# Unread products of TensorE in its pauses, and the integers of the second group of x by ScalarE

## The chip, the core and the metric

The kernel runs on one core of a Trainium2 chip. The metric is the device time of one execution in microseconds (us); of several executions the median is taken. TensorE multiplies, VectorE, ScalarE and GpSimd do the elementwise work, SyncE issues most DMAs.

## What is computed

Four residual steps on x of 4 x 1024 x 256, in float32: a cross attention with one head over a context of 77 rows, a gated two-matrix block, a cross attention with 16 heads over the same context, and a feed-forward block with fake-quantised activations and weights. The change touches the end of the third step and the fourth:

```python
def _act_fake_quant(x, clip_factor):
    scale = jax.nn.sigmoid(clip_factor) * jnp.max(jnp.abs(x)) / QMAX
    return jnp.clip(_ste_round(x / scale), -QMAX - 1.0, QMAX) * scale
...
xq = _act_fake_quant(x, clip_x[0])
gate = jnp.einsum('bsh,ih->bsi', xq, _weight_fake_quant(w_gate))
up = jnp.einsum('bsh,ih->bsi', xq, _weight_fake_quant(w_up))
h = _act_fake_quant(jax.nn.silu(gate) * up, clip_down[0])
return jnp.einsum('bsi,hi->bsh', h, _weight_fake_quant(w_down))
```

Here x has 4096 rows of 256 and the inner width is 704. Both scales need a maximum over the whole tensor: no gate product can start before all of x is normalised, and no down product before all of h is there.

## The kernel before

The rows of x are 32 tiles of 128 (NT = 32). Each engine has its own instruction stream, written out in order by hand; semaphores tie them together. Matmuls all go through the helper `mm` at L1590, PE transposes of x through L1827.

**Attention with 16 heads (`step3`).** In step s TensorE computes the scores of tile s and the output of tile s - 2: 20 products with the high fp16 halves of the probabilities (`aT_high`), then 10 with the low halves (`aT_low`), each half transposed by a DMA of SyncE (L585 high, L590 low; for the last tile L600, in two parts a half). VectorE adds the output to x (L1393) and normalises; ScalarE writes the normalised tile (L1023); VectorE takes its largest absolute value (L1440). Behind tile 31 there are no more scores to compute, so the last two tiles' products stand alone in TensorE's stream.

**Maximum of x.** VectorE reduces the 32 columns of maxima and spreads the result on a diagonal (L1468, L1470); TensorE multiplies it with ones (`share_max`) into bank 7; VectorE reduces it and computes the scale and its reciprocal `isx` (L1472 to L1476). Then x is turned into int8 in groups of four tiles (GT = 4, NG = 8). Group 0 goes in two halves: int8 (L1489), bf16 (L1492), four PE transposes (L1827), copy (L1496). Of the other groups VectorE makes the integers (`quantise`, L1484), a DMA of GpSimd widens them to bf16 (`widen_x`, L776), and a DMA of SyncE transposes them (L632). The scales `sgx` and `sux` of the products are computed at L1515 and L1516.

**Gate and up.** 44 blocks of 128 inner columns by 512 rows, 5 or 6 for each group. For block k TensorE does two gate products and two up products (bf16, 512 columns) into rotating banks; ScalarE does silu (L1050). In four of six blocks (k mod 6 in 1, 2, 4, 5) ScalarE also copies the up product (L1057) and GpSimd multiplies (L782); in the other two VectorE does (L1503). VectorE takes the maximum of every block (L1508) and makes the integers of groups 2 to 7 behind blocks 0, 3, 9, 15, 21, 27. Banks 1, 2 and 6 hold gate products.

**Maximum of h and down.** The maximum of h is shared in the same way (L1537 to L1545). Then h is turned into int8 by VectorE (L1549) and ScalarE (L1076), widened by VectorE (L1554) or by DMAs of GpSimd (L798), and multiplied with the down weights in two parts a group; VectorE scales (L1571) and adds to x (L1578), SyncE stores (L638, L646).

Of the kernel before, what the change touches and what calls it, by code (L numbers as in the profile page):

```python
# [13 lines left out]
ACT = mybir.ActivationFunctionType  # L14
# [18 lines left out]
def two_block_kernel(nc, x, ctx_T, keep_mask, add_mask, vectors, Wq0_T, Wk0, Wv0, Wo0, bo0, W_r_T, W_k_T, W_v_T,  # L33
# [32 lines left out]
    MR = 32  # L66
    W_PARTS = 3
    WARM = 16
    BQ = 2

    def key_pieces(h):
# [8 lines left out]
    with ExitStack() as ctx:  # L80
# [267 lines left out]
        def wait(eng, s, v):  # L348

            if not isinstance(v, int) or v > 0:  # L350
                eng.wait_ge(s, v)
# [102 lines left out]
        def is_tile(t):  # L454
            return 0 <= t < NT
# [195 lines left out]
        def _(pool):  # L651
# [116 lines left out]
            steps3(step3)  # L768

            def widen_x(g):  # L770
                pool.wait_ge(n4["x_integers"], g)
                if g == 2:
                    pool.wait_ge(n4["x_first_transposed"], 2)
                elif g > 2:
                    pool.wait_ge(*xqT_ready(g - 2))
                nc.gpsimd.dma_start(qb[g % 2], q8[g % 2]).then_inc(x_widened(g)[0], 16)  # L776
# [25 lines left out]
        def _(act):  # L802
# [234 lines left out]
            act.wait_ge(n0["sdrow_done"], 1)  # L1037
            nc.scalar.activation(sdrow[:, :], banks[0][:, 0:D], ACT.Copy).then_inc(n0["sdrow_placed"], 1)
            nc.scalar.activation(table, sig127[:, 0:1], ACT.Silu)

            def silu(k):
                act.wait_ge(n4["gate_done"], k + 1)
                if k == 0:
                    act.wait_ge(n4["x_scale_steps"], 3)
                if k == 3:
                    act.wait_ge(n4["x_integers"], 1)
                if k >= TURN:
                    act.wait_ge(*h_done(k - TURN))
                m = blocks[k][1]
                nc.scalar.activation(sil[k % TURN], banks[GATE[k % 3]][:, :], ACT.Silu,  # L1050
                                     scale=sgx[:, m:m + 1]).then_inc(n4["silu_ready"], 1)
# [28 lines left out]
        def _(dve):  # L1080
# [398 lines left out]
            def quantise(g):  # L1479
                if g == 2:  # L1480
                    dve.wait_ge(n["x_first_steps"], 4)
                elif g > 2:
                    dve.wait_ge(*x_widened(g - 2))
                v.tensor_scalar(q8[g % 2].rearrange("p (t c) -> p t c", t=GT), xn4[:, g * GT:(g + 1) * GT, :], isx, None,  # L1484
                                ALU.mult).then_inc(n["x_integers"], 1)
# [28 lines left out]
            place_first(1)  # L1514
            v.tensor_scalar(sgx, sg[:, :], wmx[:, 0:1], None, ALU.mult)  # L1515
            v.tensor_scalar(sux, su[:, :], wmx[:, 0:1], None, ALU.mult).then_inc(n["x_scale_steps"], 1)  # L1516
            quantise(1)
            for k in vector_blocks[:-1]:
                vector_block(k)
                if k in QUANTISED_AT:  # L1520
# [67 lines left out]
        def _(pe):  # L1588
# [151 lines left out]
            pe.wait_ge(n1["fold_low"], 2 * LAST_G)  # L1740
            pe.wait_ge(n0["addmask_steps"], ADDMASK_STEPS)

            def step3(s):
                n, i = n3, s - 2

# [39 lines left out]
                if i == NT - 1:  # L1785
                    wait(pe, n["x_after_attn3"], i)
                    o_ = attn3
                    for part, (j0, j1) in enumerate(LAST_CHUNKS):
                        pe.wait_ge(*last_landed("high", part))
                        for jj in range(j0, j1):  # L1790
                            for r in range(2):
                                mm(o_, aT[i % 2][:, jj, :], VW1[r][:, jj, batch(i), :], part + r == 0 and jj == j0, False)
                    for part, (j0, j1) in enumerate(LAST_CHUNKS):
                        pe.wait_ge(*last_landed("low", part))
                        for jj in range(j0, j1):
                            last = mm(o_, aT[i % 2][:, NJ + jj, :], VW1[0][:, jj, batch(i), :], False,
                                      part == 1 and jj == j1 - 1)
                    last.then_inc(n["attn3_out"], 1)
                elif is_tile(i):
                    wait(pe, n["x_after_attn3"], i)  # L1800
                    if i == 0:
                        all_vw_landed(pe)
                    pe.wait_ge(*landed("aT_high", i))
                    o_ = attn3
                    for jj in range(NJ):
                        for r in range(2):
                            mm(o_, aT[i % 2][:, jj, :], VW1[r][:, jj, batch(i), :], jj + r == 0, False)
                    pe.wait_ge(*landed("aT_low", i))
                    for jj in range(NJ):
                        last = mm(o_, aT[i % 2][:, NJ + jj, :], VW1[0][:, jj, batch(i), :], False, jj == NJ - 1)  # L1810
                    last.then_inc(n["attn3_out"], 1)
# [49 lines left out]
            def share_max(spread_sem, steps):  # L1861
                pe.wait_ge(steps, 2)
                mm(banks[7][:, 0:P], ones[:, :], spread[:, :], True, True).then_inc(spread_sem, 1)

            share_max(n["xmax_spread"], n["xmax_steps"])
            for k in range(2):
                pe.wait_ge(n0[f"w_transposed_{k}"], 16 * W_PARTS)
            for e in range(2):
                first_transposes(e)
            for k in range(len(blocks)):  # L1870
                gate_up(k)

            share_max(n["hmax_spread"], n["hmax_steps"])

            pe.wait_ge(n0["w_transposed_2"], 16 * W_PARTS)

# [73 lines left out]
```

## Time and profile before

| | |
|---|---|
| time before, median of 3 runs | 537.85 us (536.61 to 539.06) |
| profiled execution, its own time | 538.12 us |
| its span between first and last instruction | 536.0 us |
| mean granted clock of TensorE | 0.977 of full |
| busy: TensorE, VectorE, ScalarE, GpSimd | 91%, 85%, 71%, 64% |
| attention with 16 heads, last output product ends | 441.1 us in the span |
| first gate product | 449.7 us |
| last up product of the gate stage ends | 496.5 us |
| first down product | 504.1 us |

TensorE is the busiest engine over the whole span, but its share falls in the last fifth, where the two maxima stand. Busy time of TensorE counts the same whether its clock is granted whole or halved; the granted clock is a column of its own and has to be read beside it. Times in all rows are microseconds from the start of the span.

### The profile page before, as it was taken

To read this page: it belongs to the slowest core of one execution; us is meant where nothing else is said; L and a number is where in the kernel's file an instruction comes from. 1 tells how busy PE (TensorE), PEld (TensorE's weight loads), DVE (VectorE), ACT (ScalarE), POOL (GpSimd) and SP (SyncE) were. 2 spreads that over 40 slices of the span, in tenths; PEclk is the share of its full clock that TensorE was granted. 3 is DMA by queue.
4 is the path that set the end of the run, shared out by engine and by line. 5 is a ranking of instruction groups with operands and counts; after the bars stand their busy time and mean duration, and the time that the engine had idled before them with its cause. 6 is when DMAs were issued, how large, how long until landed. Compare 5 with 4: busy or idle time off the path is not lost. (4 is left out here: it accounts for less than half of the span.)

```text
span 536.0 us, 11065 instructions
## 1 busy us (share of the span) xinstructions
PE 487.9 (91%) x3154; PEld 335.7 (63%) x3154; DVE 454.4 (85%) x1343; ACT 380.9 (71%) x1060; POOL 342.6 (64%) x457
## 2 busy tenths in 40 slices
PE   7889999999999987999999999999999965889486
PEld 6667877787787753666566666666666652333264
DVE  2559888999999977899999888898988855999777
ACT  3565555566655647889999988888888824999581
POOL 1034554555655554988798898899988832888331
PEclk9999999999999999899999999999999987999789
DMA  7930202022132175666568887766566551432198
GB/s 273 403 135 1 40 1 41 3 39 40 20 62 40 22 198 102 119 118 119 97 125 135 159 157 132 124 116 115 114 111 102 109 98 38 101 80 59 63 350 303
DMA packets 144987, 59.84 MB, mean 112 GB/s; under 512 B 136384, under 2 KB 138144, under 8 KB 144032
## 3 DMA queue, kind: packets, MB, share of 16 engines
q1 hardware_dynamic: 140896, 50.59, 43.5%
q0 software_dynamic: 3600, 8.39, 4.7%
q8 instruction: 25, 0.41, 0.3%
q14 instruction: 34, 0.28, 0.2%
q10 hardware_dynamic: 432, 0.18, 0.1%
HBM read 13.13 MB, written 4.19 MB: 32 GB/s over the span
## 5 line engine op out<-in xcount | busy, mean ns | idle before, releaser
L1590 PE MATMUL bank<-arena,work 128*128 128x256 f16 (+2 forms) x1536 | 216.9, 300 | 13.1 <-DMA work<-work 12.1
L1590 PEld LDWEIGHTS bank<-arena,work 128*128 128x128 f16 x1536 | 147.6, 99 | 80.2 <-issue 13.9
L1590 PE MATMUL bank<-work 128*128 128x128 f32 (+3 forms) x704 | 124.3, 324 | 4.6 <-ACT work L882 2.0
L1590 PEld LDWEIGHTS bank<-work 128*128 128x128 f32 (+1 forms) x704 | 99.0, 191 | 13.8 <-POOL work L679 3.4
L715 POOL TENSOR_TENSOR work<-work,small 128x770 f32<-128x770 f32 (+1 forms) x63 | 76.0, 1227 | 19.3 <-ACT small L990 18.8
L724 POOL TENSOR_TENSOR work<-work 128x770 f16<-128x770 f32 (+1 forms) x62 | 82.9, 1358 | 5.0 <-ACT work L985 4.7
L965 ACT ACTIVATE work<-bank,small 128x77 f32<-128x77 f32 x160 | 64.3, 414 | 1.1
L1342 DVE TENSOR_REDUCE small<-bank 128x5 f32<-128x385 f32 (+1 forms) x96 | 55.2, 575 | 9.2 <-PE bank L1590 9.2
L1188 DVE BATCH_NORM_STATS2 small<-x_sb 128x6 f32<-128x256 f32 x128 | 51.2, 417 | 4.7 <-DMA x_sb<-in_x 3.7
L985 ACT ACTIVATE work<-work 128x770 f16<-128x770 f32 (+1 forms) x64 | 46.1, 720 | 2.2 <-DVE work L1382 1.4
L707 POOL TENSOR_TENSOR x_sb<-x_sb,sdrow 128x256 f32<-128x256 f32 x32 | 23.3, 728 | 32.9 <-DVE sdrow L1250 32.9
L1352 DVE TENSOR_TENSOR work<-bank,small 128x385 f32<-128x385 f32 x64 | 38.4, 600 | 6.4
L974 ACT ACTIVATE work<-work,small 128x385 f32<-128x385 f32 x64 | 41.7, 652 | 2.4 <-DVE work L1352 1.9
L1360 DVE TENSOR_REDUCE small<-work 128x5 f32<-128x385 f32 x64 | 37.8, 590 | 4.8 <-ACT work L974 3.2
L687 POOL TENSOR_TENSOR small<-small 128x2 f32<-128x2 f32 (+1 forms) x34 | 23.4, 687 | 24.1 <-DVE small L1285 21.4
L1228 DVE SCALAR_TENSOR_TENSOR work<-work,small 128x128 f32<-128x128 f32 x128 | 36.7, 348 | 2.0 <-POOL work L673 1.4
L742 POOL TENSOR_TENSOR small<-small 128x2 f32<-128x2 f32 (+1 forms) x37 | 24.9, 674 | 13.4 <-DVE small L1419 10.1
L965 ACT ACTIVATION_READ_ACCUMULATOR work<-bank,small 128x1 f32 x160 | 32.1, 201 | 0.0
L1590 PE MATMUL bank<-work,wuT 128*128 128x512 bf16 (+1 forms) x96 | 27.2, 391 | 3.8 <-DVE arena L1503 3.6
L673 POOL TENSOR_TENSOR work<-work 128x256 f32<-128x256 f32 x32 | 19.6, 614 | 16.2 <-ACT work L894 16.1
L1508 DVE TENSOR_REDUCE small<-arena 128x1 f32<-128x512 f32 x44 | 27.6, 673 | 2.0 <-POOL arena L782 1.8
L1590 PE MATMUL bank<-wdT,work 128*128 128x256 bf16 (+1 forms) x192 | 23.7, 295 | 5.1 <-DMA work<-work 3.0
(176 smaller groups left out, 870.8 us busy)
## 6 DMA issues: line engine op xcount, KB each, us to landing
work<-work POOLq DMA_DIRECT2D x11, 384.0 KB, 3.2
out_x<-x_sb SPq DMA_DIRECT2D x7, 512.0 KB, 3.8
x_sb<-in_x SPq DMA_DIRECT2D x3, 1024.0 KB, 19.7
work<-work POOLq DMA_DIRECT2D x11, 256.0 KB, 2.7
work<-work SPq DMA_TRANSPOSE x105, 3.5
xn<-xn POOLq DMA_DIRECT2D x3, 384.0 KB, 2.8
arena<-in_Wk SPq DMA_DIRECT2D x1, 1024.0 KB, 8.8
arena<-in_Wq_T SPq DMA_DIRECT2D x1, 1024.0 KB, 11.8
```

Of the source, the lines that this page charges most:

```text
L715: nc.gpsimd.tensor_tensor(part, part, rec3s[:, h0:h0 + nh].unsqueeze(2).to_broadcast([P, nh, L]), ALU.mult).then_inc(n["probs3_ready"], 1)
L724: nc.gpsimd.tensor_tensor(P16[i % 2][:, 1, cols_], es[i % 2][:, cols_], P16[i % 2][:, 0, cols_], ALU.subtract).then_inc(n["P16_ready"], 1)
L965: last = nc.scalar.activation(es[s % 2][:, h * L:(h + 1) * L], banks[3 * (s % 2)][:, h * L:(h + 1) * L], ACT.Exp, scale=unscale[:, 0:1], b ...
L974: nc.scalar.activation(part, part, ACT.Exp, scale=unscale[:, 0:1]).then_inc(n["exp3_done"], 1)
L985: nc.scalar.activation(P16[i % 2][:, 0, cols_], es[i % 2][:, cols_], ACT.Copy).then_inc(n["P16_high"], 1)
L1188: v.bn_stats(st, tile(i)).then_inc(n[tag + "_stats"], 1)
L1228: last = v.scalar_tensor_tensor(dst[:, c, :], dx[:, c, :], mu[:, c:c + 1], xT2[:, c, 0:P], ALU.mult, ALU.add)
L1342: v.tensor_reduce(mx3[:, h0:h0 + nh] if q else nmx, banks[3 * (s % 2) + q][:, 0:nh * L] .rearrange("p (h k) -> p h k", h=nh), AX.X, ALU.ma ...
L1352: v.tensor_tensor(es[s % 2][:, h0 * L:(h0 + nh) * L].rearrange("p (h k) -> p h k", h=nh), banks[3 * (s % 2) + q][:, 0:nh * L].rearrange("p ...
L1360: v.tensor_reduce(sum3[:, h0:h0 + nh], es[s % 2][:, h0 * L:(h0 + nh) * L] .rearrange("p (h k) -> p h k", h=nh), AX.X, ALU.add).then_inc(n[ ...
L1508: v.tensor_reduce(hmx[:, k:k + 1], h_block(k), AX.X, ALU.max, apply_absolute_value=True)\
L1590: return nc.tensor.matmul(o_, l, r, start=start, stop=stop)
```

## The change

A helper `keep_warm(n)` issues n products of an identity with a piece of the transposed gate weights (bf16, 512 columns) into bank 1; nobody reads them and no semaphore is raised by them. It is called with 12 in front of tile 30's output products, with 15 and 6 in front of and behind the product of the maximum of x, and with 16 and 7 around that of h. The calls wait for what makes bank 1 and the weights free to use. ScalarE makes the int8 integers of group 1 of x, and VectorE no longer does; GpSimd's widening and silu of block 3 wait for ScalarE's in its place (the semaphore `sdrow_placed`, value 2).

```diff
+    WARM_LAST_TILES, WARM_X_MAX, WARM_X_INTEGERS, WARM_H_MAX, WARM_H_INTEGERS = 12, 15, 6, 16, 7
...
             def widen_x(g):
-                pool.wait_ge(n4["x_integers"], g)
+                if g == 1:
+                    pool.wait_ge(n0["sdrow_placed"], 2)
+                else:
+                    pool.wait_ge(n4["x_integers"], g - 1)
...
             nc.scalar.activation(table, sig127[:, 0:1], ACT.Silu)
+            act.wait_ge(n4["x_scale_steps"], 2)
+            nc.scalar.activation(q8[1].rearrange("p (t c) -> p t c", t=GT), xn4[:, GT:2 * GT, :], ACT.Copy, scale=isx)\
+                .then_inc(n0["sdrow_placed"], 1)
...
                 if k == 3:
-                    act.wait_ge(n4["x_integers"], 1)
+                    act.wait_ge(n0["sdrow_placed"], 2)
...
-            quantise(1)
...
+            def keep_warm(products):
+
+                for _ in range(products):
+                    mm(banks[1][:, :], identb[:, :], wgT[:, 0, 0:512], True, True)
...
                 elif is_tile(i):
+                    if i == NT - 2:
+                        pe.wait_ge(n0["w_transposed_0"], 16 * W_PARTS)
+                        pe.wait_ge(n["scores3_shifted"], 2 * NT - 2)
+                        keep_warm(WARM_LAST_TILES)
...
+            keep_warm(WARM_X_MAX)
             share_max(n["xmax_spread"], n["xmax_steps"])
+            keep_warm(WARM_X_INTEGERS)
...
+            pe.wait_ge(n["silu_ready"], len(blocks))
+            keep_warm(WARM_H_MAX)
             share_max(n["hmax_spread"], n["hmax_steps"])
+            keep_warm(WARM_H_INTEGERS)
```

TensorE's stream at tiles 29, 30 and 31, first as it was (`arena,work` are the output products, 20 with the high and 10 with the low halves; [waits] names the semaphores):

```order
L1590 MATMUL bank<-arena,work 128x256 [waits aT_low_1]
L1590 MATMUL bank<-arena,work 128x256 x9
L1590 MATMUL bank<-arena,work 128x256 [waits aT_high_0,x_after_attn3]
L1590 MATMUL bank<-arena,work 128x256 x19
L1590 MATMUL bank<-arena,work 128x256 [waits aT_low_0]
```

And with the change:

```order
L1596 MATMUL bank<-arena,work 128x256 [waits aT_low_1]
L1596 MATMUL bank<-arena,work 128x256 x9
L1596 MATMUL bank<-wgT,identb 128x512 [waits scores3_shifted,w_transposed_0]
L1596 MATMUL bank<-wgT,identb 128x512 x11
L1596 MATMUL bank<-arena,work 128x256 [waits aT_high_0,x_after_attn3]
L1596 MATMUL bank<-arena,work 128x256 x19
L1596 MATMUL bank<-arena,work 128x256 [waits aT_low_0]
```

The twelve unread products stand between tile 29's last product and the wait for tile 30's transposed probabilities.

TensorE's stream around the maximum of x, as it was (`ident,arena` spreads the down scales, `spread,ones` shares the maximum, `identb,work` transposes group 0):

```order
L1590 MATMUL bank<-ident,arena 128x128 [waits sd_spread]
L1590 MATMUL bank<-ident,arena 128x128
L1590 MATMUL bank<-spread,ones 128x128 [waits xmax_steps]
L1827 MATMUL bank<-identb,work 128x128 [waits sdrow_placed,x_first_steps,w_transposed_1,w_transposed_0]
L1827 MATMUL bank<-identb,work 128x128 x3
```

And with the change:

```order
L1596 MATMUL bank<-ident,arena 128x128 [waits sd_spread]
L1596 MATMUL bank<-ident,arena 128x128
L1596 MATMUL bank<-wgT,identb 128x512 x15
L1596 MATMUL bank<-spread,ones 128x128 [waits xmax_steps]
L1596 MATMUL bank<-wgT,identb 128x512 x6
L1842 MATMUL bank<-identb,work 128x128 [waits sdrow_placed,x_first_steps,w_transposed_1,w_transposed_0]
L1842 MATMUL bank<-identb,work 128x128 x3
```

The maximum's product now has 15 unread ones in front of it in the queue and 6 behind. Around the maximum of h it looks alike, with 16 and 7, and with a wait for the last silu in front.

ScalarE's stream between the spread down scales and the first blocks, as it was (L1050 is silu, L1057 the copy of an up product):

```order
L1038 ACTIVATE sdrow<-bank 128x256 [waits sdrow_done]
L1039 ACT_TABLE_LOAD
L1039 ACTIVATE small<-small 128x1
L1050 ACTIVATE work<-bank,small 128x512 [waits x_scale_steps,gate_done]
L1050 ACTIVATE work<-bank,small 128x512 [waits gate_done]
```

And with the change (silu is now L1057):

```order
L1042 ACTIVATE sdrow<-bank 128x256 [waits sdrow_done]
L1043 ACT_TABLE_LOAD
L1043 ACTIVATE small<-small 128x1
L1045 ACTIVATE work<-xn,small 128x1024 [waits x_scale_steps]
L1057 ACTIVATE work<-bank,small 128x512 [waits x_scale_steps,gate_done]
L1057 ACTIVATE work<-bank,small 128x512 [waits gate_done]
```

The new conversion of 1024 elements a partition stands in front of the first silu.

## Rows read from the trace of the kernel before

**Rows 1.** Windows, TensorE: stretch, length, busy (instructions), granted clock, DMA share, GB/s.
```profile
214.20:217.60 3.40, 3.40 (x11) 0.50 0.52 98
...
432.70:436.00 3.30, 3.30 (x18) 0.50 0.74 137
436.10:441.50 5.40, 4.82 (x43) 1.00 0.22 43
...
446.30:449.70 3.40, 1.22 (x9) 0.50 0.00 0
449.70:453.10 3.40, 3.40 (x9) 0.50 0.24 77
453.20:496.40 43.20, 38.99 (x185) 1.00 0.35 80
...
501.00:507.70 6.70, 3.98 (x17) 0.50 0.17 59
...
518.00:521.30 3.30, 3.30 (x18) 0.50 1.14 418
```

**Rows 2.** Timeline, last two tiles: start, length, line, operation, operands [idle before].
```profile
431.96 5.10 PE L1590 MATMUL bank<-arena,work 128*128 128x256 f16 x30 [3.08 <-DMA work<-work]
437.64 3.45 PE L1590 MATMUL bank<-arena,work 128*128 128x256 f16 x30 [0.58 <-DVE x_sb L1393]
```

**Rows 3.** Timeline and DMA view (us to landing) of L590; then of the last L600.
```profile
430.03 1.33 SPq L590 DMA_TRANSPOSE work<-work  x1
...
work<-work SPq DMA_TRANSPOSE x1, 4.6
...
L600 SPq DMA_TRANSPOSE work<-work x4: 1206/1248/1416, 431.5 to 435.6; - x4
...
work<-work SPq DMA_TRANSPOSE x1, 2.9
```

**Rows 4.** Timeline around the maximum of x and the first gate and up products.
```profile
445.44 0.49 PE L1590 MATMUL bank<-spread,ones 128*128 128x128 f32 x2 [3.90 <-DVE spread L1470]
...
448.54 0.61 PE L1827 MATMUL bank<-identb,work 128*128 128x128 bf16 x4 [0.19 <-DVE work L1492]
...
449.67 1.03 PE L1590 MATMUL bank<-work,wgT 128*128 128x512 bf16 x2 [0.52 <-DVE work L1496]
...
453.30 0.69 ACT L1057 ACTIVATE work<-bank,small 128x512 f32<-128x512 f32 x1 [0.16 <-PE bank L1590]
...
454.14 1.27 POOL L782 TENSOR_TENSOR arena<-work 128x512 f32<-128x512 f32 x1 [2.67 <-ACT work L1057]
...
454.39 0.59 PE L1590 MATMUL bank<-work,wuT 128*128 128x512 bf16 x2
...
454.82 0.59 PE L1590 MATMUL bank<-work,wgT 128*128 128x512 bf16 x2
```

**Rows 5.** Timeline: group 1's integers, widening, first product; a ScalarE conversion.
```profile
449.79 0.75 DVE L1484 TENSOR_SCALAR work<-xn,small 128x1024 int8<-128x1024 f32 x1
...
450.84 0.63 POOL L776 DMA_DIRECT2D work<-work  x1 [7.09 <-DVE work L1484]
...
456.29 0.11 PEld L1590 LDWEIGHTS bank<-work,wgT 128*128 128x128 bf16 x2 [0.94 <-DMA work<-work]
...
507.22 1.58 ACT L1076 ACTIVATE work<-arena,small 128x1536 int8<-128x1536 f32 x1 [0.42 <-DMA work<-work]
```

**Rows 6.** Windows, gate stage: length, busy PE, PEld, DVE, ACT, POOL, clock.
```profile
460.00:470.00 10.00, 8.73 (x42) 3.17 (x40) 10.00 (x16) 9.13 (x16) 9.12 (x8) 1.00 0.52 118
```

**Rows 7.** Timeline around the maximum of h and in the down products.
```profile
495.92 1.32 ACT L1050 ACTIVATE work<-bank,small 128x512 f32<-128x512 f32 x2
...
501.15 0.80 PE L1590 MATMUL bank<-spread,ones 128*128 128x128 f32 x2 [4.68 <-DVE spread L1539]
...
507.24 1.81 PE L1590 MATMUL bank<-wdT,work 128*128 128x256 bf16 x16 [0.45 <-DMA work<-work]
...
516.71 14.04 PE L1590 MATMUL bank<-wdT,work 128*128 128x256 bf16 x116 [1.99 <-DMA work<-work]
```

## Prediction

> **What bounds the kernel now.** I read the granted clock first, then the timeline around every stretch at the low clock, then the rows that stand next on the chain of waits. The stretches of the clock [rows 1] show five places in which TensorE had paused and then worked at 0.50, which is 1.2 GHz in place of 2.4: 214 to 217, 432 to 436, 446 to 453, 501 to 507 and 518 to 521 us. The change puts unread products into three of these pauses, in front of tile 30 of the second attention, in front of and behind the maximum of x, and in front of and behind the maximum of h. The first and the last place stay as they are. So the question is how much work on the path ran at half speed there, and what is late next when it doesn't.
>
> **Tile 30.** TensorE paused for 3.08 us and then took 5.10 us for the 30 products of tile 30; the 30 alike products of tile 31 took 3.45 us at full clock [rows 2]. VectorE adds tile 30 at once when they end, and TensorE starts tile 31 behind that, so they are on the path. Taken alone that is 1.65 us. But the products come as 20 with the high halves and 10 with the low halves, and the low halves of tile 30 land only at 430.03 + 4.6 = 434.6 us [rows 3]. At full clock the first 20 end at 431.96 + 20/30 x 3.45 = 434.3, so TensorE waits until about 434.7, and the last 10 (1.15 and some 0.15 until the end is seen) end at 436.0 in place of 437.06. This edit is worth **1.1 us**, between 0 (the clock falls all the same) and 1.65. The last transpose of tile 31 is issued at 435.6 and lands 2.9 later, at 438.5 [rows 3]; tile 31 would start at 436.5 and reach the products that need it after 23 of 30, at 436.5 + 23/30 x 3.45 = 439.1, so it doesn't wait. The cost of the 12 unread products: two pairs of products of 512 columns start 0.43 us apart at full clock [rows 4], so 12 take 2.6 us of the 3.08. They end some 0.3 us before tile 30's transpose lands: nothing, and their two waits (transposed gate weights, scores of tile 31 shifted) are over when tile 29 ends.
>
> **Maximum of x.** All this starts 1.1 earlier. TensorE's last products there end at about 440.4; 15 unread ones take 3.2 us, to 443.7, and the maximum's product is wanted at 445.44 - 1.1 = 444.3 [rows 4]. No delay, at full clock. Six more (1.3 us) end at 446.1, and the first transposes of x start about 446.6. Then two things are gained. The second four transposes (0.61 us at 1.2 GHz, [rows 4]) stand between VectorE's conversion and its copy; at full clock I take 0.4, bounded by 0.3 and 0.6: 0.2 us. Then the gate and up products of the first blocks. At half clock up-product 1 was done 453.30 - 449.67 = 3.6 us after the first product, when ScalarE could copy it; GpSimd's first block followed at 454.14, and from its end VectorE runs without idle time [rows 4, 6]. At full clock eight products take 4 x 0.43 + 0.17 = 1.9 us. ScalarE then is the later one: silu 0 after 0.6, silu 1 after 1.5, copy 1 right behind it, after 2.05 us. That is 1.55 earlier. Together **1.75 us**, between 0 and 1.9. It is carried to the end of the gate and up stage, because VectorE is busy 10.00 of 10.00 us in it [rows 6]: the stage is a fixed amount of VectorE's work behind its start.
>
> **The moved integers.** VectorE's conversion of group 1 (0.75 us) lay in time in which it would have waited for the first up-product, so taking it away gains nothing there. What it carries is group 1's widening DMA and transpose: VectorE ended at 450.54, GpSimd issued at 450.84, and TensorE could begin block 5 at 456.29, its wait ended by a DMA [rows 5]: 5.75 us behind the conversion. On ScalarE the nearest row is 1.58 us for 1536 elements a partition to int8 [rows 5]; 1024 take about 1.1. ScalarE is free then (it has just loaded the silu table), starts when 1/scale is there at about 445.6, ends at 446.7, and the group is ready at about 452.5. With full-clock products silu 5 is wanted about 453.8, so block 5 is wanted at 453.2 at the latest: 0.7 us of cover. Had it stayed on VectorE (end at about 449.3, ready at 455.0) block 5 would have come 1.8 us late, of which I think up to 0.5 would have reached VectorE. So the move is a condition of the 1.75, not a gain of its own. On ScalarE silu 0 is queued behind the new instruction; it is wanted only at 449.0, 2.3 us later. On GpSimd only the widening waits for it, and nothing is due behind it until 451.2.
>
> **Maximum of h.** The last silu ends at 497.24 [rows 7]; from then 16 unread products take 3.5 us, to 500.9, and the product of the maximum is wanted at 501.15. It takes 0.49 in place of 0.80 [rows 4, 7]: **0.3 us**. The 7 products behind it end before the first down product. The twelve down products at half clock that follow gain nothing: the next wait, for the widened integers, ended with a DMA at 507.24 [rows 7], and that DMA hangs on ScalarE's conversion. From there to 516.71 the DMAs set the pace.
>
> **The sum** for the profiled execution: 1.1 + 1.75 + 0.3 = 3.15 us, from 538.12 (span 536.0) to 535.0. In that execution the low stretches lay fully over the work. The falls keep no fixed distance from the pause: one came 3.8 us after the pause began, the others 4.8, 4.4 and 3.3 [rows 1, 2, 7]; in another execution they come elsewhere and cover less. I take a fifth off, 2.55 us, from the median of the runs, 537.85: **535.3**.
>
> **Rivals.** *The clock falls again between the unread products and the gate products.* Between 446.1 and 448.4 TensorE has only eight short transposes. For it: the clock also fell behind 516.71, though TensorE had worked again for over a microsecond. Against: it stayed at 1.00 through the pauses of the gate stage [rows 1]. It would cost the 1.75 wholly if the fall comes with the first gate product, and 0.5 if it comes 1.4 us later; I price it at 1.4: 536.7. The Trainium skill speaks for this rival ("TensorE: Matmul & The Clock Gate", Part 4, PE-mode transpose): it says that transposes don't count as the activity that gives the full clock. By that rule the transposes of x wouldn't help to hold it and 536.7 would be the likelier number; no row here tells it, since the clock was low before, during and behind them.
>
> *The change doesn't do what it says*: unread products leave the clock as it was, and all three terms go: 537.8. Against it: every stretch of dense products behind a fall brought the clock back [rows 1].
>
> *Slower*: the clock is already low when the unread products begin. Then they take 0.43 each [rows 1, 4] and TensorE's queue is in order, so the maxima wait for them: 15 x 0.43 = 6.45 us in a pause of 3.9, and 16 x 0.43 = 6.9 from 497.24 against 501.15. That is 2.6 + 3.1 later, less 1.1 for tile 30: 542.4. It decides as soon as over nine of them run at low clock. Against: before all three TensorE is busy for many microseconds at 1.00 [rows 1].
>
> *The last low stretch goes too.* In the down products 116 took 14.04 us, 3.3 of them at half speed, behind a pause of 1.99 [rows 7]. That pause stays, but everything before it is 3 us earlier against the clock's own changes; if the fall misses it, up to 1.7 more are gained: 533.6. It can as well come where it did.
>
> **How the numbers follow.** Forecast as described 0.50 (535.3, by itself 534.2 to 536.5 with the spread of the runs of before, 536.61 to 539.06); clock falls at the transposes 0.20; last stretch gone 0.12; nothing happens 0.09; slower by the queue 0.04; the rest, such as a late group 1, 0.05. The range takes in the forecast, 533.6 and 536.7: **533.4 to 537.4**. A measurement of this kernel can tell 0.5% from no change, 2.7 us; that bound lies at 535.2, so the forecast's case is split between faster and the same: faster 0.42, same 0.53, slower 0.05.
>
> **What would show it.** Clock at 1.00 from 218 us to the pause in the down products. Tile 30's products in about 4.0 us with a wait for the low halves inside. Product of the maximum of x at about 444.3, first gate product at 448.4, first GpSimd block at 451.2 (454.14 before), and the last of VectorE's reductions 2.9 earlier. Block 5 waiting on silu and not on a DMA. Product of the maximum of h in 0.5 us, at a distance from VectorE's spread as before. I am wrong if the clock is at 0.50 at the first gate product, if a maximum's product starts behind an unread one, or if the gate stage ends as late as before though it started earlier.

## The result, and the profile after

| | before | changed |
|---|---|---|
| median of the runs beside each other | 537.85 us (535.83 to 539.06) | 534.3 us (534.05 to 536.21) |
| ratio | | 0.9943, 95% interval 0.9923 to 0.9962 |
| profiled execution, its own time | 538.12 us | 534.26 us |
| its span | 536.0 us | 532.3 us |
| mean granted clock of TensorE | 0.977 | 0.996 |

The medians lie 3.6 us apart, and the ratio says 0.6%; 535.3 was forecast. Later two more comparisons of the same two kernels, on other occasions, gave ratios of 0.9906 (0.9873 to 0.994) and 0.9933 (0.9905 to 0.996).

The clock first. These are windows of the changed kernel, TensorE alone (stretch, length, busy with instructions, granted clock, DMA share, GB/s); they answer to [rows 1]:

```profile
214.10:217.50 3.40, 3.40 (x12) 0.50 0.53 100
217.60:430.00 212.40, 205.30 (x1516) 1.00 0.67 122
432.70:436.00 3.30, 3.02 (x27) 1.00 0.74 139
446.30:449.70 3.40, 2.03 (x14) 1.00 0.24 77
449.70:453.10 3.40, 3.40 (x17) 1.00 0.42 77
...
498.00:505.00 7.00, 3.84 (x23) 1.00 0.18 59
515.00:521.30 6.30, 4.35 (x40) 1.00 1.13 410
```

In 449.7 to 453.1 TensorE is busy all 3.40 us as before, but finishes 17 products where it finished 9. Busy time alone would show nothing. Up to the last product only the stretch at 214 us is still at half clock; such a stretch is called a low stretch below.

The last two tiles, timeline of TensorE (start, length, line, operation, operands, idle time before and what ended it), to set beside [rows 2]. The first row, the mask of the last tile's scores, is a mark used below; before it stood at 421.99.

```profile
422.19 0.38 PE L1596 MATMUL bank<-mask,ones 32*128 32x385 bf16 x3
...
428.93 2.75 PE L1596 MATMUL bank<-wgT,identb 128*128 128x512 bf16 x12
432.16 2.34 PE L1596 MATMUL bank<-arena,work 128*128 128x256 f16 x20 [0.48 <-DMA work<-work]
434.79 1.26 PE L1596 MATMUL bank<-arena,work 128*128 128x256 f16 x10 [0.28 <-DMA work<-work]
436.63 3.45 PE L1596 MATMUL bank<-arena,work 128*128 128x256 f16 x30 [0.58 <-DVE x_sb L1400]
```

Twelve unread products end 0.48 us before tile 30's high halves land. The products with the high halves take 2.34 us, then TensorE waits 0.28 us for the low halves, as the prediction had it.

TensorE around the maximum of x, beside [rows 4]:

```profile
440.37 3.40 PE L1596 MATMUL bank<-wgT,identb 128*128 128x512 bf16 x15
444.43 0.49 PE L1596 MATMUL bank<-spread,ones 128*128 128x128 f32 x2 [0.66 <-DVE spread L1477]
444.75 1.46 PE L1596 MATMUL bank<-wgT,identb 128*128 128x512 bf16 x6
446.76 0.38 PE L1842 MATMUL bank<-identb,work 128*128 128x128 bf16 x4 [0.56 <-DVE work L1499]
447.53 0.40 PE L1842 MATMUL bank<-identb,work 128*128 128x128 bf16 x4 [0.38 <-DVE work L1499]
448.45 0.60 PE L1596 MATMUL bank<-work,wgT 128*128 128x512 bf16 x2 [0.52 <-DVE work L1503]
...
452.77 0.59 PE L1596 MATMUL bank<-work,wgT 128*128 128x512 bf16 x2
```

and, on the same stretch, ScalarE and GpSimd:

```profile
445.67 1.15 ACT L1045 ACTIVATE work<-xn,small 128x1024 int8<-128x1024 f32 x1 [0.51 <-DVE small L1483]
...
450.54 0.68 ACT L1064 ACTIVATE work<-bank,small 128x512 f32<-128x512 f32 x1
...
451.37 1.26 POOL L786 TENSOR_TENSOR arena<-work 128x512 f32<-128x512 f32 x1 [3.63 <-ACT work L1064]
```

The product of the maximum waits for VectorE, not for the 15 unread ones (0.66 us free). From the first gate product to GpSimd's first block it is 451.37 - 448.45 = 2.92 us; it was 454.14 - 449.67 = 4.47 [rows 4]. Block 5's first gate product stands at 452.77 with no wait in front.

Around the maximum of h and in the down products, beside [rows 7]:

```profile
494.49 3.63 PE L1596 MATMUL bank<-wgT,identb 128*128 128x512 bf16 x16 [0.82 <-ACT work L1057]
498.35 0.49 PE L1596 MATMUL bank<-spread,ones 128*128 128x128 f32 x2 [0.23 <-DVE spread L1545]
500.96 1.69 PE L1596 MATMUL bank<-wdT,work 128*128 128x256 bf16 x12 [0.61 <-DVE work L1560]
504.92 10.49 PE L1596 MATMUL bank<-wdT,work 128*128 128x256 bf16 x96 [2.27 <-DMA work<-work]
...
521.42 4.30 PE L1596 MATMUL bank<-wdT,work 128*128 128x256 bf16 x40 [0.91 <-DMA work<-work]
526.60 1.05 PE L1596 MATMUL bank<-wdT,work 128*128 128x256 bf16 x8 [0.88 <-DMA work<-work]
```

The first twelve down products take 1.69 us where they took 2.72, but the next wait grows: 2.27 us until a DMA lands. The 116 products that ran through in 14.04 us [rows 7], with 3.3 us at half clock in them, are now cut by four waits for DMAs. In the second execution of the changed kernel a low stretch fell into the down products too,

```profile
504.40:507.80 3.40, 3.30 (x19) 0.50 0.87 296
```

and in the third at 506.9 to 510.3. From the first down product to the end of the last those two took 26.83 and 26.30 us, this one 26.69.

**Cutting the execution into pieces.** Executions of one kernel lie some us apart (532.1 to 536.2 for the changed one, 535.4 to 542.1 for the one before), so the experiments are read by pieces of their profiled executions, each the distance between two rows like those above: from the last tile's mask to the product of the maximum of x; from there to GpSimd's first block; to the product of the maximum of h; to the first down product; to the end of the last one. The first column is where the mask starts.

| kernel | mask | to max of x | to GpSimd's block | to max of h | to down | to the end |
|---|---|---|---|---|---|---|
| before | 421.99 | 23.45 | 8.70 | 47.01 | 2.92 | 26.68 |
| changed | 422.19 | 22.24 | 6.94 | 46.98 | 2.61 | 26.69 |
| changed, second time | 420.29 | 22.27 | 6.95 | 46.97 | 2.62 | 26.83 |
| changed, third time | 423.13 | 22.23 | 6.96 | 46.99 | 2.61 | 26.30 |
| no unread in front of tile 30 | 424.12 | 23.44 | 6.95 | 46.98 | 2.61 | 28.25 |
| none around max of x | 423.37 | 22.25 | 9.01 | 46.34 | 2.62 | 27.40 |
| none around max of h | 423.95 | 22.36 | 6.94 | 47.11 | 2.89 | 28.08 |
| none at all, ScalarE's integers stay | 423.36 | 24.61 | 8.71 | 46.65 | 2.88 | 27.43 |
| integers by VectorE again | 422.39 | 22.18 | 6.95 | 47.68 | 2.61 | 26.66 |
| 24 in place of 15 | 422.09 | 23.38 | 6.85 | 47.00 | 2.61 | 26.54 |
| transposes in their place | 424.60 | 22.43 | 6.95 | 46.90 | 2.61 | 26.71 |
| two more places | 424.49 | 23.53 | 6.96 | 46.99 | 2.61 | 26.37 |
| one more place | 423.41 | 22.27 | 6.96 | 46.96 | 2.61 | 26.45 |
| only in front of the maxima | 423.29 | 22.23 | 8.49 | 47.01 | 2.60 | 28.77 |

In three executions of the changed kernel the four middle pieces agree within 0.04 us, the start within 2.8 and the down products within 0.5. What one of these four shows is therefore sharp, and what a median shows is not. A piece still says only that something in it changed; what it was has to be read from the rows in it. By pieces the change gave 1.21 (tile 30) + 1.76 (maximum of x) + 0.03 + 0.31 (maximum of h) - 0.01 = 3.30 us, of which 0.20 was lost again to a later start: the last product ends 3.10 us earlier. The last stores are issued another 0.6 us earlier.

### The profile page after: what moved, and what is told of

Read it like the earlier page. It is cut to its first block and busy times, and to the rows that moved or that the text cites. A ratio compares the mean times of both kernels' runs of the same rounds, so it can differ in the third digit from the quotient of the medians.

```text
span 532.3 us, 11178 instructions
## 1 busy us (share of the span) xinstructions
PE 494.0 (93%) x3210; PEld 337.1 (63%) x3210; DVE 454.0 (85%) x1342; ACT 381.1 (72%) x1061; POOL 342.5 (64%) x457
## 5 line engine op out<-in xcount | busy, mean ns | idle before, releaser
L1596 PE MATMUL bank<-wdT,work 128*128 128x256 bf16 (+1 forms) x192 | 21.4, 273 | 5.9 <-DMA work<-work 5.2
```

The costliest lines, as they stand in the source:

```text
L1596: return nc.tensor.matmul(o_, l, r, start=start, stop=stop)
```

## The experiments

Each was measured beside the kernel before. The number is the median, with the ratio to the kernel before and its interval.

**Unread products left out, place by place.** The edits are to one line:

```diff
-    WARM_LAST_TILES, WARM_X_MAX, WARM_X_INTEGERS, WARM_H_MAX, WARM_H_INTEGERS = 12, 15, 6, 16, 7
+    WARM_LAST_TILES, WARM_X_MAX, WARM_X_INTEGERS, WARM_H_MAX, WARM_H_INTEGERS = 0, 15, 6, 16, 7
```

> Unread products 0, 15, 6, 16, 7: none in front of tile 30. The theory (each place pays by the work that ran at 1.2 GHz there): the clock falls to 0.50 in tile 30's products as before, they end 1.1 us later, everything behind is as in the changed kernel: 534.3 + 1.1 = 535.4 us. Rival 1 (tile 30 is hidden behind the transposes of tile 31): 534.3. Rival 2 (the fall behind tile 29 also reaches into the products of the maximum of x): those 15 start at half clock and hold the maximum, 536.5 or more.

Measured: 536.63 us (0.9978, 0.9957 to 0.9998). The first piece is 23.44 us in place of 22.24, 1.20 longer, and nothing else up to the down products differs:

```profile
434.09 5.10 PE L1596 MATMUL bank<-arena,work 128*128 128x256 f16 x30 [3.07 <-DMA work<-work]
439.77 3.45 PE L1596 MATMUL bank<-arena,work 128*128 128x256 f16 x30 [0.58 <-DVE x_sb L1400]
```

These are the lengths of [rows 2] to the hundredth. Both rivals fall: tile 30 is not hidden, and the 15 products of the maximum of x start at full clock.

With 12, 0, 0, 16, 7:

> Unread products 12, 0, 0, 16, 7: none around the maximum of x. The theory: the clock is at 0.50 in the first blocks of gate and up products, GpSimd's first block comes 1.75 us later behind the maximum than in the changed kernel: 534.3 + 1.75 = 536.05 us; if the low stretch in the down products comes back too, 536.6. Rival (VectorE would have made the time up within the gate stage, so that only tile 30 and the maximum of h count): 534.3 to 534.8, with the last of VectorE's reductions at the same time as in the changed kernel.

Measured: 538.42 us (1.0005, 0.9983 to 1.0027). The clock is low from before the product of the maximum until 455.2 us, longer than in the kernel before (446.3 to 453.1), so that product takes 0.79 us in place of 0.49 (a window, then the timeline):

```profile
444.90:455.20 10.30, 7.02 (x22) 0.50 0.23 53
...
445.62 0.79 PE L1596 MATMUL bank<-spread,ones 128*128 128x128 f32 x2 [3.90 <-DVE spread L1477]
```

GpSimd's first block comes 9.01 us behind the maximum in place of 6.94, 2.07 later, and the stage behind it is 0.64 shorter (46.34); together 1.43 us. The stage behind makes up a third, not all: the rival falls in the main. How it makes it up is told with the kernel that has no unread products at all. The low stretch in the down products did not come back.

With 12, 15, 6, 0, 0:

> Unread products 12, 15, 6, 0, 0: none around the maximum of h. The theory: the product of the maximum takes 0.8 in place of 0.5 us, 534.6 us; nothing else is on the path at half clock. Rival (the unread products there are also what took away the low stretch in the down products): that stretch comes back and the kernel loses 0.6 us more, 535.2.

Measured: 537.01 us (0.9981, 0.9957 to 1.0004). The pieces up to the first down product show 0.12 + 0.13 + 0.28 us. The clock is at half over nearly all of the first 28 down products (12 and 16),

```profile
498.40:508.60 10.20, 5.67 (x26) 0.50 0.27 91
```

and the last piece is 28.08 us where the changed kernel had 26.30 to 26.83. That looks like a loss of over a microsecond in the down products, which neither theory had. But the kernel without products at tile 30 had 28.25 there at full clock. So it isn't shown to be the clock.

With 0, 0, 0, 0, 0:

> Unread products 0 in all five places; what is left of the change is that ScalarE makes the integers of group 1 of x. The theory (the move is a condition and no gain of its own while the clock is low): 537.8 us, with GpSimd's first block as late behind the maximum as before. Rival (block 5 no longer waits 0.94 us for group 1's transpose, and VectorE gets that back): up to 0.9 less, 536.9. Rival 2 (silu 0 queues behind the conversion and is late): 538 or more.

Measured: 538.59 us (1.0002, 0.9978 to 1.0025). GpSimd's first block comes 8.71 us behind the maximum, as before (8.70). The stage behind it is 46.65 in place of 47.01, 0.36 shorter. That looks like the second half of the rival, the wait of block 5 given back. The rows speak against it: in the kernel before VectorE has no idle time over 0.1 us from 455.4 us to beyond that wait, so there was nothing to give back. What differs is one of its conversions to int8, which overlaps GpSimd's work in both. First the kernel before, then this one:

```profile
456.70 2.33 DVE L1484 TENSOR_SCALAR work<-xn,small 128x1024 int8<-128x1024 f32 x1
```

```profile
459.24 1.12 DVE L1491 TENSOR_SCALAR work<-xn,small 128x1024 int8<-128x1024 f32 x1
```

In the kernel with nothing around the maximum of x, whose stage is 0.64 us shorter, it took 0.86 us. Both had the clock low over the gate and up products for longer (4.1 and 5.0 us from the first one, 3.4 in the kernel before). The kernel with products only in front of the maxima, below, has the move and a low clock for 3.5 us; its conversion takes 2.33 us and its stage 47.01, as before. So the 0.36 us isn't shown to be the move's. Another row of this execution matters more:

```profile
433.31 6.29 PE L1596 MATMUL bank<-arena,work 128*128 128x256 f16 x30 [3.06 <-DMA work<-work]
```

Tile 30's products took 6.29 us here, all at half clock, where they took 5.10 in the execution of the kernel before [rows 2]. Without unread products the fall can cost 2.4 us at this place (24.61 against 22.24) and not only 1.2.

**VectorE makes the integers of group 1 again**, with all unread products:

```diff
-            act.wait_ge(n4["x_scale_steps"], 2)
-            nc.scalar.activation(q8[1].rearrange("p (t c) -> p t c", t=GT), xn4[:, GT:2 * GT, :], ACT.Copy, scale=isx)\
-                .then_inc(n0["sdrow_placed"], 1)
...
+            quantise(1)
```

> All unread products stay, but VectorE makes the integers of group 1 again and ScalarE doesn't. The theory of the prediction: the group is ready 2.5 us later, block 5's first gate product waits about 1.8 us for its DMA transpose, and up to 0.5 us of that reaches VectorE and the end: 0.5 us over the changed kernel. Rival 1 (it lies wholly in TensorE's slack): as the changed kernel. Rival 2 (VectorE's first block also starts behind the 0.75 us of conversion and is not covered any more at full clock, and the late block 5 adds to it): 1.2 us or more over the changed kernel.

Measured: 534.87 us (0.9943, 0.9916 to 0.997); the changed kernel beside it 533.92 (0.9906, 0.9873 to 0.994). The stage behind GpSimd's first block is 47.68 in place of 46.98, 0.70 longer. VectorE's conversion, TensorE's wait and the late up product:

```profile
448.72 0.75 DVE L1485 TENSOR_SCALAR work<-xn,small 128x1024 int8<-128x1024 f32 x1
...
455.63 0.60 PE L1591 MATMUL bank<-work,wgT 128*128 128x512 bf16 x2 [2.54 <-DMA work<-work]
...
458.22 0.75 DVE L1504 SCALAR_TENSOR_TENSOR arena<-bank,small,work 128x512 f32<-128x512 f32 x1 [0.61 <-ACT work L1051]
```

The conversion itself costs nothing: it ends before VectorE's first block, and GpSimd's block is where it was. Block 5 waits 2.54 us, and VectorE then idles 0.61 us for a silu where it had no gap. The mechanism is the prediction's, and the price 0.70 where it said up to 0.5. The 0.70 is a net figure: a later conversion took 0.75 us here and 1.63 in the changed kernel, and VectorE idled for another 0.39 us.

**Too many unread products** (12, 24, 6, 16, 7):

> 24 unread products in front of the product of the maximum of x in place of 15. The theory (TensorE's queue is in order, and what stands in it holds the maximum): 15 of them took 3.40 us and left 0.66 us free; nine more take 9 x 0.216 = 1.95 us, so the maximum's product starts 1.3 us later, the piece from the mask to it is 23.5 in place of 22.2 us, and the kernel takes 1.3 us more than the changed one. Rival (VectorE's transposes and integers behind it have slack): the product is late by 1.3 us and GpSimd's first block by less than 0.5.

Measured: 536.17 us (0.9957, 0.9935 to 0.998); the changed kernel beside it 534.67 (0.9933, 0.9905 to 0.996).

```profile
440.29 5.34 PE L1596 MATMUL bank<-wgT,identb 128*128 128x512 bf16 x24
445.47 0.38 PE L1596 MATMUL bank<-spread,ones 128*128 128x128 f32 x2
```

The product of the maximum now has no wait for VectorE; it stands right behind the unread ones, 23.38 us from the mask against 22.23. Of these 1.15 us, 1.05 are still there at the product of the maximum of h. The slower rival of the prediction has this mechanism: the queue holds what it is asked to hold. It did not happen in the changed kernel because its products ran at full clock and left 0.66 and 0.23 us free.

**Only in front of the maxima** (12, 15, 0, 16, 0):

> Unread products 12, 15, 0, 16, 0: those behind the two maxima are left out. The theory (what keeps the clock is that the pause in front of the maximum is filled; behind it only 1 to 2 us are left): time and granted clock as in the changed kernel. Rival (the 6 and the 7 are needed, since TensorE has only eight short transposes between the maximum and the first gate product): the clock is at 0.50 in the first gate or down products in the profiled execution, 0.5 to 1.8 us over the changed kernel.

Measured: 537.14 us (0.9972, 0.995 to 0.9994), against 534.67 of the changed kernel beside it. Windows and timeline:

```profile
445.50:449.50 4.00, 1.27 (x10) 1.00 0.03 8
449.60:453.00 3.40, 3.40 (x9) 0.50 0.57 129
504.20:514.40 10.20, 7.96 (x41) 0.50 0.68 238
```

```profile
445.52 0.49 PE L1596 MATMUL bank<-spread,ones 128*128 128x128 f32 x2 [0.66 <-DVE spread L1477]
447.86 0.38 PE L1842 MATMUL bank<-identb,work 128*128 128x128 bf16 x4 [1.85 <-DVE work L1499]
...
449.54 1.04 PE L1596 MATMUL bank<-work,wgT 128*128 128x512 bf16 x2 [0.52 <-DVE work L1503]
```

The theory falls and the rival stands. The clock holds through the maximum and is gone at the first gate product: GpSimd's block comes 8.49 us behind the maximum, 1.53 later; from the first gate product to it are 4.47 us, as in the kernel before. Filling the pause in front is worth nothing here without the 1.46 us of products behind. The same happens at the maximum of h, where the clock is low from 504.2 and the last piece is 28.77.

**Transposes in place of products.** Each unread product becomes four PE transposes of 128 columns, also unread:

```diff
-                    mm(banks[1][:, :], identb[:, :], wgT[:, 0, 0:512], True, True)
+                    for q in range(4):
+                        nc.tensor.transpose(banks[1][:, q * 64:(q + 1) * 64].bitcast(BF16), wgT[:, 0, q * P:(q + 1) * P], identb[:, :])
```

> Every unread product of 512 columns is replaced by four PE transposes of 128 columns, which nobody reads either and which take TensorE about as long. The theory from this case's rows (what keeps the clock is that TensorE works, whatever it does): granted clock and time as in the changed kernel, 0 to 0.5 us over it. Rival (the Trainium skill, TensorE: Matmul & The Clock Gate, Part 4, PE-mode transpose: transposes don't count as activity for the clock): the clock is at 0.50 behind all three pauses as in the kernel before, the transposes themselves run at half clock and hold the maxima: 3 us or more over the changed kernel.

Measured: 535.79 us (0.9952, 0.9925 to 0.9978), 1.9 over the changed kernel beside it, where the theory had 0 to 0.5 and the rival 3 or more. The median leaves it open; windows and timeline don't:

```profile
443.00:449.00 6.00, 5.31 (x88) 1.00 0.00 0
497.00:504.00 7.00, 6.31 (x98) 1.00 0.01 4
```

```profile
442.97 3.51 PE L1753 MATMUL bank<-identb,wgT 128*128 128x128 bf16 x60
447.03 0.49 PE L1596 MATMUL bank<-spread,ones 128*128 128x128 f32 x2 [0.55 <-DVE spread L1477]
```

Sixty transposes take 3.51 us at a clock of 1.00 and hold it for the gate products: every piece behind the mask is within 0.2 us of the changed kernel's. The Trainium skill ("TensorE: Matmul & The Clock Gate", Part 4, PE-mode transpose) says that transposes don't count as busy TensorE in the same way, and that the full clock doesn't engage for them. This measurement goes against it, and decides: they held a clock that was full when they began. Whether transposes alone would bring a low clock back, no run here shows. In this execution what is over lies in front of the mask (424.60), where no edit is.

**Two more places.** 7 unread products in the last pause of the second step, and 10 in front of the scores of tile 1 of the third:

```diff
+                    if t2 == NT - 1:
+                        pe.wait_ge(n1["fold_low"], 2 * LAST_G)
+                        for _ in range(7):
+                            mm(banks[3][:, :], G1[0][:, 0, 0, 0:P], G1[0][:, 0, 0, 0:512], True, True)
...
+                    if s == 1:
+                        for _ in range(10):
+                            mm(banks[6][:, :], G1[0][:, 0, 0, 0:P], G1[0][:, 0, 0, 0:512], True, True)
```

> The changed kernel with unread products in two further pauses, ahead of what was the first low stretch (at 214 us in the kernel before, at 203 to 205 us in four of the kernels since): 7 of 512 columns in front of the last product of the second step (a pause of 1.8 us at 200 to 201.8) and 10 in front of the scores of tile 1 (a pause of 2.4 us at 210.6 to 213). The theory (a low stretch costs by the work it covers): no fall between 195 and 220 us; the 48 products at 213 took 8.54 in place of 6.58 us, so about 1.9 us are gained over the changed kernel. Rival (this part of the step is paced by VectorE, which is behind): 0.5 us or less, the time gained at 214 is lost again before 420.

Measured: 536.43 us (0.9953, 0.9928 to 0.9977), 2.5 over the changed kernel beside it. The clock is at 1.00 through 530 us:

```profile
202.00:206.00 4.00, 3.92 (x21) 1.00 0.19 40
213.00:217.00 4.00, 3.06 (x20) 1.00 0.20 41
230.00:530.00 300.00, 275.55 (x1931) 1.00 0.61 127
```

and the kernel is no faster for it. In the first piece it even lost 1.3 us, to a transpose of tile 31 that landed late (a wait of 1.16 us for a DMA inside tile 31's products). The rival holds as to the time: at full clock tile 1 waits 1.78 us for a DMA between its products with the high and with the low halves, where the changed kernel at half clock had no wait inside. That VectorE paces this part, as the rival had it, is not shown; the waits seen are for DMAs.

**One more place**, the second step's pause alone:

> The changed kernel with 7 more unread products in the pause at the end of the second step, at 198 to 202 us, and none in front of tile 1. Of the nine profiled executions so far, those whose first low stretch lay at 203 to 206 us had tile 1 about 1.9 us later and kept that to the end of the third step; where it lay at 214, or nowhere, tile 4 came at 235.3. The theory: the fall at 203 never comes, and the median is up to 1.5 us below the changed kernel's. Rival (it only moves the fall on to the next pause, at 210 us, where it costs nothing either): also below the changed kernel, with a low stretch at 213. Rival 2 (the unread products push back what stands behind them in the second step): as much above it.

Measured: 535.32 us (0.9951, 0.9926 to 0.9975), against 534.67. The falls at 203 and at 213 us are both gone; the first low stretch lies at 506.3 to 509.7. First the products at 203 with the fall, in the kernel without products at tile 30, whose mask of tile 4 stood at 237.05:

```profile
203.40 3.62 PE L1596 MATMUL bank<-arena,work 128*128 128x385 f16 x12
```

then the kernel with one more place:

```profile
203.49 2.14 PE L1596 MATMUL bank<-arena,work 128*128 128x385 f16 x12
...
214.16 2.14 PE L1596 MATMUL bank<-arena,work 128*128 128x385 f16 x12 [3.11 <-DMA work<-work]
...
236.37 0.37 PE L1596 MATMUL bank<-mask,ones 32*128 32x385 bf16 x3
```

and the changed kernel beside it, its third execution, with its low stretch at 213:

```profile
236.11 0.37 PE L1596 MATMUL bank<-mask,ones 32*128 32x385 bf16 x3
```

Twelve products are 1.5 us shorter, but tile 1 waits 3.11 us for its transposes, and tile 4 comes only 0.7 us earlier. The changed kernel has its tile 4 at 235.31, 235.42 and 236.11 in its three executions, and in the third it waits 2.96 us for the same transposes without any product added. So the theory, which wanted up to 1.5 us, falls. Between the two rivals the runs don't decide: the medians are 0.65 us apart and the intervals overlap, and the waits differ by 0.15 us. No version tried has a lower median than the changed kernel.

**The changed kernel twice more**, as the base of the last two groups:

> The changed kernel once more, on one chip with the three that follow. The theory: the kernel before spreads over 2 to 4 us from execution to execution because its low stretches fall now here and now there; the changed kernel has lost most of them, so it is 3.2 us below the kernel before again (ratio 0.994), with a narrower spread. Rival (the first 0.9943 was in part the luck of one chip, since each of the three places taken out alone cost 1.9 to 3.3 us, which together is more than the whole): a ratio of 0.996 or more.

> The changed kernel a third time, as the base of the three that follow on the same chip. The theory: 3 to 5 us below the kernel before. In its profiled execution the pieces keep their lengths whatever the start does: 22.2 us from the last tile's mask to the product of the maximum of x, 6.95 from there to GpSimd's first block, 47.0 to the product of the maximum of h, 2.6 to the first down product. What differs between executions is then only the part before (420.3 to 424.6 us so far) and the down products (26.4 to 28.3). Rival: these pieces differ by over 0.3 us from one execution of the same kernel to another, and then the comparison by pieces proves little.

Measured: 533.92 and 534.67 us, with the ratios told at the top. The pieces kept their lengths (table), so the rivals of both fall. A narrower spread was forecast too: 2.7 and 1.7 us from the lowest to the highest, against 6.6 and 6.2 for more executions of the kernel before.

## Why the prediction was right, and where its parts were not

**Tile 30**: 1.1 forecast, 1.21 measured, with the wait for the low halves inside. From the first row with high halves to the end it took 3.9 us (4.0 forecast). Undone alone, it gave 1.20 back. Right.

**Maximum of x**: 1.75 forecast, 1.76 + 0.03 measured. The sum is right and so is its split: 0.21 us up to the first gate product (0.2 forecast) and 1.55 from there to GpSimd's block (1.55). ScalarE's copy of up product 1 started 2.09 us after the first gate product (2.05). Product of the maximum 444.43 (444.3 forecast), first gate product 448.45 (448.4), GpSimd's block 451.37 (451.2). Leaving out the products behind the maximum alone took back 1.53, which leaves out the 0.21 of the transposes. Leaving out those in front as well took back 1.43 net, with the low stretch longer and the stage behind 0.64 shorter.

**The moved integers**: "a condition of the 1.75, not a gain of its own". The conversion took 1.15 us (1.1 forecast) and group 1's transpose, issued at 449.47, landed 3.0 us later, at 452.5 as forecast. But block 5 was wanted at 452.77, not 453.2: the cover was 0.3 us and not 0.7. Left on VectorE it costs 0.70 (up to 0.5 forecast), because TensorE reached block 5 earlier and waited 2.54 us and not 1.8. That it is no gain of its own stands: with the move and the clock low over the first gate products as before, the stage behind GpSimd's block took 47.01 us, as before. The 0.36 us by which it was shorter without any unread products go with a conversion of 1.12 us in place of 2.33, not with block 5's wait.

**Maximum of h**: 0.3 forecast, 0.31 measured. The end of the unread products left 0.23 us until the maximum's. Right.

**The down products.** The forecast left the stretch at 518 where it was, and had as a rival (chance 0.12) that it goes too, for 1.7 us. It went, and the piece is 26.69 us against 26.68: the waits for DMAs took its place. What happened is the rival's; what it was worth is nothing beyond the 0.5 us by which this piece varies in the changed kernel. The step of that rival that failed is "up to 1.7 more are gained", which counted TensorE's half-speed time as if it were on the path.

**The discount.** From the sum of 3.15 I took a fifth, since in other executions the falls "come elsewhere and cover less". This is the weakest step. With no unread products at all, another execution lost 2.4 us at tile 30 and not 1.2: the fall can cover more just as well. The medians fell by 3.55 us, 4.7 and 3.3 in the three comparisons; without the discount the forecast would have been 534.7, nearer to each.

**The rival that the clock falls again** behind the maximum had 0.20 and 536.7. It isn't what the changed kernel does, but the run without the products behind the maxima shows it as a real mechanism with the price given: 1.53 us at GpSimd's block (1.4 forecast). The 6 products decide it, and not the kind of work: the eight transposes of x were too little there, while 24 unread transposes in place of the 6 products held the clock.

**The slower rival's bound.** It says that over nine of the unread products at low clock decide it. Its own numbers give fewer: 15 at full clock take 3.24 us of the 3.9, each at low clock adds 0.216, and so already the fourth holds the maximum. Its 3.1 us at the maximum of h are 3.0 from its terms. Neither touches the forecast; none of them ran at low clock.

**What stays open.** The three places undone one by one cost 2.7, 4.2 and 2.9 us by their ratios (0.9978, 1.0005 and 0.9981 against 0.9927, the mean of the changed kernel's three), each give or take 1.5, and 1.2, 1.4 and 0.5 by their pieces. All three undone together cost 4.0 by the ratio and 4.1 by the middle pieces, less than the sum of the three single losses by their ratios (9.8): these hold something that doesn't add up. In the profiled executions the excess lies before the last tile's mask, and in the down products (28.25, 27.40 and 28.08). All five kernels that left unread products out had their first low stretch at 203 to 205 us, with tile 4 of the third step 1.7 to 3.3 us later than 235.3 (in the one without products around the maximum of h 1.6 of the 3.3 lie ahead of the stretch); so had the one with transposes, and none of the others. No instruction that the edits touch stands before that point. Whether this is chance, these runs can't say. Nor is it settled whether the low clock over the first down products costs time there: with it on the first twelve of them the last piece was 26.68, 27.43, 28.08 and 28.77, without it 26.30 to 26.83 eight times, 27.40 and 28.25. Three of the eight had 3.4 us of low clock further on, at 504 to 510 us (26.83, 26.30 and 26.45).

## What to carry to other kernels

Read the granted clock beside busy time, and price a low stretch by what ends last in it: half-speed products in front of a wait for a DMA were worth nothing here, and eight of them in front of a busy VectorE were worth 1.5 us. Fill a pause on both sides of the short instruction that it waits for, and count that the fill at full clock ends before the awaited result: here 0.66 and 0.23 us were left, and 1.95 us more of it cost 1.15. When medians scatter by as much as the effect, compare the lengths of pieces between fixed rows of the profiles; they repeated to 0.04 us. Then look into the piece before naming the cause: 0.36 us that seemed to be a wait given back went with a conversion beside GpSimd's work.

## What the runs showed of the hardware

- PE transposes keep TensorE's clock at 2.4 GHz as products do (1.00 through three pauses filled with nothing else; 60 of 128 columns took 3.51 us). The clock was full when they began; that they bring it back isn't shown.
- The low stretch does not come at the same work in each execution of a kernel: the first one lay at 213 to 214 us in three executions of the changed kernel and in the one of before, at 203 to 205 in six kernels that are the same up to there, and nowhere before 530 us in two more. With it at 203 tile 4 of the third step came 1.7 us later in the kernel without products at tile 30, whose twelve products there took 3.62 us in place of 2.14; at 214 it cost nothing that shows (tile 4 at 235.3 in the changed kernel's first execution, and in the kernel with VectorE's integers, which had no low stretch there).
- VectorE's conversion of 1024 elements a partition from float32 to int8 took 0.74 or 0.75 us while GpSimd did nothing, and mostly 1.62 to 2.35 us beside GpSimd's blocks of 512 elements. At one and the same place it took 2.33 us in the kernel before, 1.12 without any unread product and 0.86 with none around the maximum of x; in the second of these the GpSimd block that began during it took 1.74 us in place of 1.26.
- Fifteen unread products in front of the maximum of x did not keep the clock by themselves; with six more behind it (1.46 us) the first gate products ran at 1.00, without them at 0.50.
